# Attention scores in fp32 from four 32-row strips of the array, in place of stacked bf16 parts

## Chip, cores and metric

The kernel runs on one core of a Trainium2 chip. The metric is device time in microseconds (us); lower is better.

## What is computed

The reference is a two-layer network on x of 16 sequences x 512 positions x 128 channels: a gated convolution and a local-attention block, then a full-attention block gated by a soft mixture of experts. The change touches the full attention alone, with 16 heads of 8 channels:

```
q = apply_rope(proj(Wq, bq), rope)
k = apply_rope(proj(Wk, bk), rope)
v = apply_rope(proj(Wv, bv), rope)
scores = jnp.einsum('bhqd,bhkd->bhqk', q, k) / math.sqrt(hd)      # hd = 8
probs = jax.nn.softmax(scores, axis=-1)
out = jnp.einsum('bhqk,bhkd->bhqd', probs, v)
out = apply_rope(out, -rope)
x = x + (out @ Wo.T + bo) * silu(ffn)
```

## The kernel before

The full attention (class Full) is the last stage, from about 2356 us to the end. Every engine has its own method (sync, gpsimd, tensor, scalar, vector) with a program written out by hand; the engines meet at semaphores. TensorE takes its instructions in the written order, so one that waits holds all behind it.

A sequence b has 64 slots of one head and 128 keys each, slot = 8 x key + 4 x n + j, where j is one of four heads of a group. In a slot, `weigh` (L1464) multiplies the keys of a head with all its queries into one of PSUM banks 3 to 5, taken in turn, and ScalarE exponentiates the bank into h_pt (L1579). In the same slot `maximum` (L1449) multiplies 128 queries with all keys, for the next sequence, into one of banks 0 to 2 in turn, and VectorE reduces the bank to its negated row maximum (L1654). A bank is taken again three slots later, when its reader is done: `wait_ge(maxed, at - 2)` and `wait_ge(exp, at - 2)`. After each fourth slot `apply` (L1474) multiplies four heads' exponentials with the values in four 32-column tiles of the array. I call four slots with their apply a round; a sequence has 16.

Between these stand, at fixed slots, the projections of Q and K two sequences ahead (`heads`, L1431, four per sequence), those of V (`values`, L1438), four transposes of the result (`divide`), `flip_back`, the output projection (`project`, L1493) and two transposes of the maxima (`fold`, L1457). These share PSUM bank 6.

Q and K are fp32. They are split into three bf16 parts each (ScalarE casts L1555 and L1560, GpSimd subtractions L1354 and L1359), written to DRAM scratch three times over and read back as stacks of 72 rows, so that one bf16 matmul over 96 rows gives the score to nearly fp32 accuracy. The maxima go the same way: VectorE splits them into three parts (L1662 to L1671), and ScalarE's queue writes them out (L1566) and reads them back as rows 72 to 74 of Q against three rows of ones in K, so the matmul subtracts the maximum. The maxima of sequence 0 run alone, 64 slots ahead of the first weigh; VectorE blanks the stacks first (L1631, L1632).

```
def maximum(b, u):
    pe.wait_ge(self.maxed, at - 2)
    pe.e.matmul(ps[:, at % 3, :], QS[0:KR, k, h, 128 * qt:128 * qt + 128], KS[0:KR, k, h, :], ...)
```

Of the kernel before, what the change touches and what calls it, by code (L numbers as in the profile page):

```python
# [8 lines left out]
F32 = mybir.dt.float32  # L9
# [6 lines left out]
NB = 16  # L16
# [1220 lines left out]
class Full:  # L1237


    H, D, KR = 16, 8, 96  # L1240

    def __init__(self, k, c2, XT2, X1D, GD, QKD, MXD, ident, wqk_in, ones_in, none_in, wvT_in, woT_in, colb_in,
                 bvB_in, boB_in, rope_c, rope_t, out):
        self.k, self.XT2, self.X1D, self.GD, self.QKD, self.MXD = k, XT2, X1D, GD, QKD, MXD
        self.ident, self.ones_in, self.none_in, self.out = ident, ones_in, none_in, out
        self.ins = (wqk_in, wvT_in, woT_in, colb_in, bvB_in, boB_in, rope_c, rope_t)
        H, D, KR = self.H, self.D, self.KR
# [21 lines left out]
        self.QS, self.KS = sb("h_qs", [KR, 3, H, T], BF16), sb("h_ks", [KR, 3, H, T], BF16)  # L1269
        self.rot, self.part = sb("h_rot", [128, 2, T]), sb("h_part", [128, 3, T], BF16)  # L1270
# [3 lines left out]
        self.mx, self.mt, self.mp = sb("h_mx", [128, 2, 64]), sb("h_mt", [32, 128]), sb("h_mp", [32, 3, 128], BF16)  # L1274
# [6 lines left out]

    def stacked(self, lane, b):

        lane.wait_ge(self.qk_back[b % 3], self.qk_base[b % 3] + 48 * (b // 3 + 1))

    def sync(self, sp):
# [5 lines left out]
        def blank(j):  # L1292
            sp.wait_ge(self.blanked, 2 * j + 1)
            sp.e.dma_start(self.KS[72:75, j, :, :].rearrange("p h t -> p (h t)"), self.ones_in).then_inc(self.ones_put, 16)

        def other_parts(b, s):
            if b >= NB:
                return
            k, back = b % 3, self.qk_back[b % 3]
            sp.wait_ge(self.rested, 2 * b + s + 1)  # L1300
            sp.wait_ge(back, self.qk_base[k] + 48 * (b // 3))
            for n in range(3):
                to = self.QKD[k, s, :, n] if s == 0 else self.QKD[k, s, n]
                sp.e.dma_start(to.rearrange("a p t -> p a t"), self.part[:, :, :]).then_inc(self.qk_out[s], 16)
            sp.wait_ge(self.qk_out[s], 48 * (b + 1))
            sp.wait_ge(self.weighed, 64 * (b - 2))
            sp.wait_ge(self.blanked, 2 * k + 2)
            dst = (self.QS, self.KS)[s]
            sp.e.dma_start(dst[0:72, k, :, :].rearrange("p h t -> p (h t)"),
                           self.QKD[k, s].rearrange("m a (i h) t -> (m a i) (h t)", i=8)).then_inc(back, 16)  # L1310
            if s == 0:
                sp.e.dma_start(self.QS[72:75, k, :, :].rearrange("p h t -> p (h t)"), self.none_in).then_inc(back, 16)

        blank(0)
        other_parts(0, 0)
        other_parts(0, 1)
        blank(1)
        blank(2)
        other_parts(1, 0)
        other_parts(1, 1)  # L1320
        for b in range(NB + 1):
            k = b % 2
            other_parts(b + 2, 0)
            if b:
                sp.wait_ge(self.x1_put, b)
                sp.e.dma_start(self.out[b - 1].rearrange("(c p) h -> p c h", p=128),
                               self.X1[:, 1 - k]).then_inc(self.fin_out[1 - k], 16)
# [5 lines left out]
            other_parts(b + 2, 1)  # L1333
# [3 lines left out]
    def gpsimd(self, g):  # L1337
        rot, part, m4 = self.rot, self.part, self.m4
# [7 lines left out]
        def heads(b, s):  # L1346
            if b < NB:
                g.wait_ge(self.rotated, 4 * b + 2 * s + 2)
                g.e.tensor_tensor(rot[:, 0, :], rot[:, 0, :], rot[:, 1, :], ALU.add).then_inc(self.added, 1)  # L1349

        def first_part(b, s):
            if b < NB:
                g.wait_ge(self.part0, 2 * b + s + 1)
                g.e.tensor_tensor(rot[:, 1, :], rot[:, 0, :], part[:, 0, :], ALU.subtract).then_inc(self.rest, 1)  # L1354

        def other_parts(b, s):
            if b < NB:
# [610 lines left out]
```

## Time and profile before

| what | us |
|---|---|
| median of 3 runs (3356.18 to 3361.73) | 3359.78 |
| the profiled execution | 3354.31 |
| its span, first to last instruction | 3352.5 |
| full attention, first maximum to last weigh | 2411.6 to 3333.4 |

The profile shows one execution. "PE" is a TensorE matmul, "PEld" a weight load that can overlap it, DVE VectorE, ACT ScalarE, POOL GpSimd. A 512-column fp32 matmul shows as two records, each with a weight load. The granted clock is a share of TensorE's full 2.4 GHz.

### The profile page before, as it was taken

The numbers are of one execution on the slowest core, as the hardware profiler recorded it, in microseconds if no ns is written. First come the engines' busy times: TensorE is split into PE (matmuls) and PEld (weight loads), VectorE is DVE, ScalarE is ACT, GpSimd is POOL, SyncE is SP. The second block draws the span as 40 slices with busy tenths as digits, with TensorE's granted clock in tenths as the row PEclk, the third lists the DMA queues.
The fourth block names the chain that finished last, engine by engine and source line by source line (L and its number), as shares of the span: only waits on it lengthen the run. The fifth ranks groups of instructions, "written<-read, shape, count | busy, mean of one in ns | idle before, by whom it ended". The sixth has DMA issues, their size and how long they took to land.

```text
span 3352.5 us, 55638 instructions
## 1 busy us (share of the span) xinstructions
PE 2960.5 (88%) x20718; PEld 1613.8 (48%) x20844; DVE 2450.9 (73%) x5263; ACT 1785.3 (53%) x4719; POOL 1249.1 (37%) x1131
## 2 busy tenths in 40 slices
PE   5997899999798799999979499999399999999998
PEld 3993455556543355555634266666123333333332
DVE  7323888888486788888678566664598888888883
ACT  3112566666432366666622366665057676766676
POOL 0002887877200788878500111111113232323221
PEclk8657899999899799999999699999589999999999
DMA  5411111111100011111100211100343333333320
GB/s 141 107 31 67 23 24 24 34 24 35 30 1 20 12 24 35 24 25 33 35 7 0 60 39 38 38 26 10 89 108 107 97 107 97 107 97 107 97 78 14
DMA packets 166444, 173.61 MB, mean 52 GB/s; under 512 B 22619, under 2 KB 153989, under 8 KB 161669
## 3 DMA queue, kind: packets, MB, share of 16 engines
q1 hardware_dynamic: 159774, 166.86, 18.5%
q10 hardware_dynamic: 6400, 3.18, 0.4%
q8 instruction: 166, 2.72, 0.3%
q14 instruction: 104, 0.85, 0.1%
HBM read 85.34 MB, written 55.31 MB: 42 GB/s over the span
## 4 chain that ended last, share of the span: by engine, by line
PE 70%; DVE 13%; ACT 11%; issue 3%; DMA 2%; SPq 0%; POOL 0%; POOLq 0%; ACTq 0%; DVEq 0%
PE ps L475 7%; PE ps L1474 7%; PE ps L104 6%; PE ps L1449 6%; PE ps L1464 6%; ACT l_pm L554 5%; PE ps L500 4%; PE ps L510 3%; PE ps L485 3%; PE ps L263 3%; PE ps L759 3%; PE ps L765 2%; PE ps L771 2%; DVE h_mx L1654 2%; DVE l_nmx L629 2%
## 5 line engine op out<-in xcount | busy, mean ns | idle before, releaser
L1654 DVE TENSOR_REDUCE h_mx<-ps 128x1 f32<-128x512 f32 x1024 | 646.0, 681 | 74.1 <-PE ps L1449 74.1
L1579 ACT ACTIVATE h_pt<-ps 128x512 f32<-128x512 f32 x1024 | 549.3, 601 | 225.1 <-PE ps L1464 219.6
L554 ACT ACTIVATE l_pm<-ps,l_nmx 128x128 f32<-128x128 f32 x1024 | 366.8, 384 | 204.5 <-DVE l_nmx L629 204.5
L1449 PE MATMUL ps<-h_ks,h_qs 96*128 96x512 bf16 x1024 | 398.0, 391 | 38.0 <-DMA h_ks<-in_ones 23.9
L1464 PE MATMUL ps<-h_qs,h_ks 96*128 96x512 bf16 x1024 | 387.8, 384 | 6.2 <-ACT h_pt L1579 5.9
L461 POOL TENSOR_TENSOR l_t<-l_t 128x1024 f32<-128x1024 f32 x128 | 302.2, 2361 | 135.6 <-DVE l_t L620 135.6
L475 PE MATMUL ps<-l_wq,R 128*128 128x512 f32 x512 | 268.6, 651 | 59.6 <-DVE l_t L620 41.3
L429 POOL TENSOR_TENSOR l_pm<-l_pm,l_rc 128x1024 f32<-128x1024 f32 x128 | 243.2, 1900 | 146.2 <-DVE l_rc L652 146.1
L1474 PE MATMUL ps<-h_pt,h_va 128*32 128x512 f32 x2048 | 273.3, 606 | 0.0
L454 POOL TENSOR_TENSOR l_t<-l_t,l_inv 128x1024 f32<-128x1024 f32 x128 | 243.9, 1905 | 0.0
L1464 PEld LDWEIGHTS ps<-h_qs,h_ks 96*128 96x128 bf16 x1024 | 98.8, 98 | 283.4 <-ACT h_pt L1579 173.6
L612 DVE TENSOR_TENSOR l_t<-ps,l_tc 128x512 f32<-128x512 f32 x256 | 174.1, 680 | 83.1 <-PE ps L475 81.1
L554 ACT ACTIVATION_READ_ACCUMULATOR l_pm<-ps,l_nmx 128x1 f32 x1024 | 226.9, 222 | 0.0
L629 DVE TENSOR_REDUCE l_nmx<-ps 128x4 f32<-128x512 f32 x256 | 173.7, 686 | 56.5 <-PE ps L500 55.0
L104 PE MATMUL ps<-ident_s,l_t 128*128 128x128 f32 x1024 | 162.5, 287 | 58.7 <-ACT l_vt L583 56.0
L1349 POOL TENSOR_TENSOR h_rot<-h_rot 128x512 f32<-128x512 f32 x32 | 40.6, 1270 | 439.8 <-DVE h_rot L1638 439.8
L1449 PEld LDWEIGHTS ps<-h_ks,h_qs 96*128 96x128 bf16 x1024 | 100.7, 98 | 183.3 <-DVE h_mx L1654 93.9
L563 ACT ACTIVATE l_sq<-ps 128x512 f32<-128x512 f32 x128 | 76.7, 599 | 190.5 <-PE ps L475 190.5
L422 POOL MEMSET l_kt<- 128x512 f32 x2 | 1.1, 525 | 471.7 <-DMA s_scratch<-m_s 292.2
L620 DVE TENSOR_TENSOR l_t<-ps,l_ts 128x512 f32<-128x512 f32 x256 | 174.0, 680 | 0.0
L906 POOL TENSOR_TENSOR e_eb<-e_eb,e_rb 128x2048 f32<-128x2048 f32 x16 | 57.6, 3602 | 297.2 <-DVE e_rb L1187 297.2
L475 PEld LDWEIGHTS ps<-l_wq,R 128*128 128x128 f32 x512 | 93.5, 203 | 149.2 <-issue 88.6
(214 smaller groups left out, 6191.6 us busy)
## 6 DMA issues: line engine op xcount, KB each, us to landing
qk_scratch<-h_part SPq DMA_DIRECT2D x96, 384.0 KB, 3.5
h_qs<-qk_scratch SPq DMA_DIRECT2D x16, 1152.0 KB
h_ks<-qk_scratch SPq DMA_DIRECT2D x16, 1152.0 KB
c_w<-in_taps SPq DMA_DIRECT2D x32, 512.0 KB, 5.3
l_vs<-l_vt SPq DMA_DIRECT2D x32, 512.0 KB, 5.7
l_vs<-l_vt SPq DMA_DIRECT2D x32, 384.0 KB, 3.7
a_xin<-in_x SPq DMA_DIRECT2D x16, 256.0 KB, 5.6
s_scratch<-m_s SPq DMA_DIRECT2D x16, 256.0 KB, 2.0
```

What stands on the lines that cost most here:

```text
L104: ins_ = pe.e.transpose(out[:, 128 * c:128 * c + 128], ins(c), ident)
L429: g.e.tensor_tensor(self.PM[:, k], self.PM[:, k], bc(self.rc[:, k, :], (2, 128)), ALU.mult).then_inc(s["scaled"], 1)
L454: g.e.tensor_tensor(t, t, bc(self.inv[:, b % 2, 16 * c:16 * c + 16], (2, 64)), ALU.mult).then_inc(s["unit"], 1)
L461: g.e.tensor_tensor(t, t, self.T2[:, u % 2, :], ALU.add).then_inc(s["mixed"], 1)
L475: ins = pe.e.matmul(ps[:, h, :], R[:, b, c * 128:c * 128 + 128], WQ[:, h * 512:h * 512 + 512], start=True, stop=True)
L554: ins = a.e.activation(self.PM[:, k, w8, :], ps[:, 4 + half, 128 * (w8 % 4):128 * (w8 % 4) + 128], ACT.Exp, bias=self.nmx[:, k, w8:w8 + 1] ...
L629: v.e.tensor_reduce(self.nmx[:, i % 2, 4 * half:4 * half + 4], ps[:, 4 + half, :].rearrange("p (w t) -> p w t", t=128), AX, ALU.max, negat ...
L1449: pe.e.matmul(ps[:, at % 3, :], QS[0:KR, k, h, 128 * qt:128 * qt + 128], KS[0:KR, k, h, :], start=True, stop=True).then_inc(self.seen, 1)
L1464: pe.e.matmul(ps[:, 3 + at % 3, :], KS[0:KR, k, h, 128 * kt:128 * kt + 128], QS[0:KR, k, h, :], start=True, stop=True).then_inc(self.weigh ...
L1474: ins = pe.e.matmul(ps[32 * j:32 * j + 32, 7, :], self.VA[:, k, at:at + 32], self.PT[:, key % 2, j, n, :], start=(kt == 0), stop=(kt == 3) ...
L1579: a.e.activation(self.PT[:, key % 2, j, n, :], ps[:, 3 + at % 3, :], ACT.Exp, scale=1.0 / math.sqrt(8.0)).then_inc(self.exp, 1)
L1654: v.e.tensor_reduce(mx[:, b % 2, u:u + 1], ps[:, at % 3, :], AX, ALU.max, negate=True).then_inc(self.maxed, 1)
```

## The change

Q and K stay fp32 and are written once to scratch by SyncE. They come back as 8 rows per head at partitions 32j to 32j+7, for four groups of heads. Score matmuls take 8 rows (maximum) or 9 (weigh, with the maximum as ninth row of Q against a row of ones in K) of one 32-row strip, a head of each j per strip. Casts, subtractions, stacks and their blanks go. K is filled with ones once by GpSimd. A maximum's columns are permuted (`seat`) so that its strip is (slot + 2) % 4 while weigh's is slot % 4. The maxima run 52 slots ahead, not 64; fold moves from slots 3 and 35 to 14 and 47, the fold's DMAs from slots 9, 16, 41, 48 to 17, 22, 49, 54, and each fold comes back by four one-row DMAs on ScalarE's queue, not one. Both sequences' first projections now run before the first maxima. On SyncE the two gate loads now lead each turn and the output store stands before the last read-back.

```diff
-    H, D, KR = 16, 8, 96
+    H, D, LEAD = 16, 8, 52
-        self.QS, self.KS = sb("h_qs", [KR, 3, H, T], BF16), sb("h_ks", [KR, 3, H, T], BF16)
-        self.rot, self.part = sb("h_rot", [128, 2, T]), sb("h_part", [128, 3, T], BF16)
+        self.QS, self.KS = sb("h_qs", [128, 3, 4, T]), sb("h_ks", [128, 3, 4, T])
+        self.rot, self.HD = sb("h_rot", [128, 2, T]), sb("h_hd", [128, 2, T])
+    def seat(u):
+        j, qt, g = (u + 2) % 4, u // 4 % 4, u // 16
+        return j, g, qt, 32 * (g // 2) + 8 * j + 4 * (g % 2) + qt
...
+                for j in range(4):
+                    sp.e.dma_start(dst[32 * j:32 * j + 8, k, :, :].rearrange("p g t -> p (g t)"),
+                                   self.QKD[k, s, 32 * j:32 * j + 32, :].rearrange("(d g) t -> d (g t)", g=4)
+                                   ).then_inc(self.qk_back[k], 16)
...
+        g.e.memset(self.KS[:, :, :, :], 1.0).then_inc(self.ones, 1)
...
+            j, g, qt, _ = self.seat(u)
             pe.wait_ge(self.maxed, at - 2)
-            pe.e.matmul(ps[:, at % 3, :], QS[0:KR, k, h, 128 * qt:128 * qt + 128], KS[0:KR, k, h, :],
-                        start=True, stop=True).then_inc(self.seen, 1)
+            pe.e.matmul(ps[:, at % 3, :], QS[32 * j:32 * j + 8, k, g, 128 * qt:128 * qt + 128],
+                        KS[32 * j:32 * j + 8, k, g, :], start=True, stop=True).then_inc(self.seen, 1)
...
             pe.wait_ge(self.exp, at - 2)
-            pe.e.matmul(ps[:, 3 + at % 3, :], KS[0:KR, k, h, 128 * kt:128 * kt + 128], QS[0:KR, k, h, :],
-                        start=True, stop=True).then_inc(self.weighed, 1)
+            pe.e.matmul(ps[:, 3 + at % 3, :], KS[32 * j:32 * j + 9, k, g, 128 * kt:128 * kt + 128],
+                        QS[32 * j:32 * j + 9, k, g, :], start=True, stop=True).then_inc(self.weighed, 1)
...
-        for u in range(64):
+        for s in range(2):
+            heads(1, s, 0)
+            heads(1, s, 1)
+        for u in range(self.LEAD):
             if u == 36:
                 fold(0, 0)
-            maximum(0, u)
+            maximum(u)
...
                 if b < NB:
                     weigh(b, key, n, j)
-                    maximum(b + 1, slot)
+                    maximum(64 * b + slot + self.LEAD)
...
+                for j in range(4):
+                    a.e.dma_start(self.QS[32 * j + 8:32 * j + 9, b % 3, 2 * half:2 * half + 2, :].rearrange("p g t -> p (g t)"),
+                                  self.MXD[half, 8 * j:8 * j + 8, :].rearrange("(o r) t -> o (r t)", o=1)
+                                  ).then_inc(self.mx_back[half], 16)
...
-                v.step(v.e.tensor_copy(mp[:, 0, :], mt[:, :]))
-                v.settle()
-                v.step(v.e.tensor_tensor(mt[:, :], mt[:, :], mp[:, 0, :], ALU.subtract))
-                v.settle()
-                v.step(v.e.tensor_copy(mp[:, 1, :], mt[:, :]))
-                v.settle()
-                v.e.tensor_tensor(mp[:, 2, :], mt[:, :], mp[:, 1, :], ALU.subtract).then_inc(self.mp_put, 1)
+                v.e.tensor_copy(mt[:, half, :], ps[0:32, 6, 0:128]).then_inc(self.mt_put, 1)
```

## Rows read from the trace of the kernel before

**Rows 1.** The page: span, and TensorE's granted clock in 40 slices (tenths).

```profile
span 3352.5 us, 55638 instructions
PEclk8657899999899799999999699999589999999999
```

**Rows 2.** Busy time by stretch: maxima alone, one sequence, weighs alone (x: records).

```profile
core 0: us, PE busy (x) PEld busy (x) DVE busy (x) ACT busy (x) POOL busy (x), PEclk, DMA share, GB/s
2411.00:2455.00 44.00, 36.67 (x73) 8.44 (x74) 41.44 (x71) 3.75 (x5) 7.22 (x6) 0.66 0.39 110
2900.00:2955.00 55.00, 53.49 (x299) 18.79 (x292) 48.05 (x88) 38.10 (x74) 17.20 (x20) 1.00 0.37 104
3292.00:3334.00 42.00, 38.42 (x227) 10.69 (x229) 6.38 (x18) 36.42 (x71) 6.32 (x8) 1.00 0.07 20
```

**Rows 3.** Instructions of the score tiles: duration ns min/median/max, first and last start.

```profile
L1449 PE MATMUL ps<-h_ks,h_qs x1024: 377/379/634, 2411.6 to 3291.9; 96*128 96x512 bf16 x171
L1464 PE MATMUL ps<-h_qs,h_ks x1024: 377/379/634, 2455.0 to 3333.4; 96*128 96x512 bf16 x171
```

**Rows 4.** Timeline, TensorE: first weighs of sequences 8 and 9 (start, us, line).

```profile
2900.84 0.39 PE L1464 MATMUL ps<-h_qs,h_ks 96*128 96x512 bf16 x1
...
2956.77 0.39 PE L1464 MATMUL ps<-h_qs,h_ks 96*128 96x512 bf16 x1
```

**Rows 5.** Timeline: one round with nothing between, apply to apply.

```profile
3289.41 1.06 PE L1474 MATMUL ps<-h_pt,h_va 128*32 128x512 f32 x8
...
3290.41 0.39 PE L1464 MATMUL ps<-h_qs,h_ks 96*128 96x512 bf16 x1
3290.64 0.38 PE L1449 MATMUL ps<-h_ks,h_qs 96*128 96x512 bf16 x1
...
3290.84 2.06 ACT L1579 ACTIVATE h_pt<-ps 128x512 f32<-128x512 f32 x4 [0.88 <-PE ps L1464]
...
3291.06 2.48 DVE L1654 TENSOR_REDUCE h_mx<-ps 128x1 f32<-128x512 f32 x4 [0.29 <-PE ps L1449]
...
3291.80 0.10 PEld L1449 LDWEIGHTS ps<-h_ks,h_qs 96*128 96x128 bf16 x1 [0.20 <-DVE h_mx L1654]
3291.93 0.38 PE L1449 MATMUL ps<-h_ks,h_qs 96*128 96x512 bf16 x1
3292.24 0.16 PEld L1474 LDWEIGHTS ps<-h_pt,h_va 128*32 128x32 f32 x8 [0.35 <-issue]
```

**Rows 6.** Timeline: an fp32 matmul over the whole array, and its reader.

```profile
2901.71 1.02 PE L1431 MATMUL ps<-R,h_wa 128*128 128x512 f32 x2
...
2902.57 0.38 PE L1464 MATMUL ps<-h_qs,h_ks 96*128 96x512 bf16 x1
...
2902.77 0.75 DVE L1638 SCALAR_TENSOR_TENSOR h_rot<-ps,h_cb,h_rc 128x512 f32<-128x512 f32 x1
```

**Rows 7.** Timeline, local attention: fp32 in 64x64 tiles, then the whole array.

```profile
635.18 0.86 PEld L500 LDWEIGHTS ps<-l_kt,l_qt 64*64 64x64 f32 x32 [0.42 <-issue]
635.18 1.10 PE L500 MATMUL ps<-l_kt,l_qt 64*64 64x128 f32 x32
...
636.22 1.12 PE L516 MATMUL ps<-l_wq,R 128*128 128x512 f32 x2
```

**Rows 8.** Busy time by stretch, L267 alone (32-row fp32 tiles, 48 columns).

```profile
130.00:130.80 0.80, 0.80 (x13) 0.80 (x12) 0.50 0.00 0
```

**Rows 9.** Timeline: start of the full attention.

```profile
2356.60 1.10 POOL L1339 MEMSET h_va<- 128x1198 f32 x1 [35.10 <-DMA g_scratch<-e_go]
...
2364.21 2.05 PE L1431 MATMUL ps<-R,h_wa 128*128 128x512 f32 x2 [11.22 <-DMA h_rt<-in_rope_t]
...
2373.66 2.08 PE L1431 MATMUL ps<-R,h_wa 128*128 128x512 f32 x2 [7.40 <-DVE h_rot L1638]
2375.77 0.75 DVE L1638 SCALAR_TENSOR_TENSOR h_rot<-ps,h_cb,h_rc 128x512 f32<-128x512 f32 x1 [2.17 <-PE ps L1431]
2376.57 0.50 PEld L1431 LDWEIGHTS ps<-R,h_wa 128*128 128x128 f32 x2 [2.42 <-DVE h_rot L1638]
```

More of the change, by code:

```diff
@@ L1290, in sync @@
             sp.e.dma_start(dst, src).then_inc(self.w, 16)
[L1292 to L1312, printed above, removed]
@@ L1321, in sync @@
+        for b in range(2):
+            heads_out(b, 0)
+            heads_out(b, 1)
+            heads_back(b, 0)
+            heads_back(b, 1)
         for b in range(NB + 1):
             k = b % 2
[L1323 to L1327, printed above, removed]
             if b < NB:
@@ L1517, in tensor @@
                     heads(b + 2, 0, 0)
-                if slot == 3:
-                    fold(b, 1)
                 if slot == 5:
@@ L1523, in tensor @@
                     divide(b - 1, 3)
+                if slot == 14:
+                    fold(b, 1)
                 if slot == 21 and b:
@@ L1533, in tensor @@
                     heads(b + 2, 1, 1)
-                if slot == 35:
-                    fold(b + 1, 0)
                 if slot == 36:
@@ L1539, in tensor @@
                     divide(b, 1)
+                if slot == 47:
+                    fold(b + 1, 0)
                 if slot == 58:
@@ L1701, in vector @@
         values(0)
-        blank(1)
-        blank(2)
-        for u in range(64):
-            if u == 6:
-                heads(1, 0, 0)
-            if u == 10:
-                heads(1, 0, 1)
-            if u == 28:
-                heads(1, 1, 0)
-            if u == 32:
-                heads(1, 1, 1)
+        for s in range(2):
+            heads(1, s, 0)
+            heads(1, s, 1)
+        for u in range(self.LEAD):
             if u == 36:
                 fold(0, 0)
-            maximum(0, u)
+            maximum(u)
         for b in range(NB + 1):
@@ L1719, in vector @@
                     heads(b + 2, 0, 0)
-                if slot == 3:
-                    fold(b, 1)
                 if slot == 5:
@@ L1725, in vector @@
                     divide(b - 1, 3)
+                if slot == 14:
+                    fold(b, 1)
                 if slot == 22:
@@ L1733, in vector @@
                     heads(b + 2, 1, 1)
-                if slot == 35:
-                    fold(b + 1, 0)
                 if slot == 36:
@@ L1741, in vector @@
                     gate(b)
+                if slot == 47:
+                    fold(b + 1, 0)
                 if slot == 58:
@@ L1744, in vector @@
                 if b < NB:
-                    maximum(b + 1, slot)
+                    maximum(64 * b + slot + self.LEAD)
 def program(nc, x, w_in, b_in, taps, bab, w_out, b_out, wqkv, q_scale, k_scale, wo, ln_g, ln_b, w1, b1, w2, b2,
             wqk, bqk, wvT, bv, woT, bo, gamma_x, gamma_slot, slots, e_w1, e_w2,
-            ident, identb, masks, trig, rope_t, rope_c, ones, none, out):
+            ident, identb, masks, trig, rope_t, rope_c, out):
     with ExitStack() as ctx:
```

185 lines of the change are left out of this document (70 added, 115 removed).

## Prediction, made before the change was run

> **What bounds the kernel now.** I read the page first for the span and the clock [rows 1], then the busy time of the last stage in three stretches [rows 2], then the first and last start of the score matmuls [rows 3], then single rounds. The reader is to see in [rows 2] that in a sequence TensorE is busy 53.5 of 55 us at full clock, VectorE 48.1, ScalarE 38.1, GpSimd 17.2, the DMA engines 0.37: TensorE bounds, VectorE is next. Two weighs 64 slots apart give a sequence of 2956.77 - 2900.84 = 55.93 us [rows 4]; first to last weigh is 3333.4 - 2455.0 = 878.4 us [rows 3]. A round with nothing in it takes 3292.24 - 3289.41 = 2.83 us [rows 5]: six scores from 3290.64 to 3291.93, so 0.215 each and 1.72 for eight; 1.00 from the apply to the next weigh; and 0.094 lost between the last score's 0.215 and the apply. That last gap, the change from one shape of tile to another, I call the drain, 0.09.
>
> In the same round is the loop that matters here. The maximum that starts at 3290.64 is read from 3291.06, 0.42 later; its reduce lets a weight load go at 3291.80, 0.74 after its own start. So a bank's turn is 0.42 + 0.74 = 1.16 us of a 2.83 us round. It is short enough to hide.
>
> **The score matmuls.** The same 2048 scores become fp32. A full fp32 matmul of 512 columns holds the array 2902.57 - 2901.71 = 0.86 us, and its reader starts 2902.77 - 2901.71 = 1.06 after it [rows 6]. Fewer rows don't shorten it: 32-row fp32 tiles of 48 columns take 0.08 us a record at half clock (ten in 0.80 us; 13 touch the stretch) [rows 8], so 0.04 at full clock and 0.43 for 512 columns, and two records make 0.86 again. What saves the change is that tiles overlap. In the local attention 32 records of 128 columns in 64x64 tiles take from 635.18 to 636.22 with both drains [rows 7]; one after the other they would need 32 x 0.43 / 4 = 3.44. So two row halves and two column halves run at once, in fp32, and I take four row strips to do the same: four scores in 0.86, as much work per us as bf16's 4 x 0.215. TensorE's work thus stays; what grows is the time from start to reader, 0.42 to 1.06.
>
> Two prices come on top. After a change of tiles, or after a wait, an fp32 weight load of 128 columns isn't hidden: two records that follow the 64x64 tiles span 1.12 [rows 7] where two in a stream span 1.02 [rows 6], 0.10 more. And each drain now stands between strips and everything else, the projections and transposes too, which had the scores' shape before.
>
> **The round.** I walk the queue, time 0 at the end of an apply. Drain to 0.09; weigh, maximum, weigh, maximum start in four strips, with 0.10 for weights; strips are free at 1.05. The first maximum's reader starts at 0.09 + 0.10 + 1.06 = 1.25, its bank is free at 1.25 + 0.74 = 1.99. Third weigh and third maximum go at 1.05, but the fourth maximum needs the first one's bank: there are three banks and four maxima in a round, and the apply stands behind it in the queue. So it starts at 1.99, waits 0.10 for weights, ends at 2.95; drain to 3.04; the apply takes 1.00 less a drain, 0.91, to 3.95. A plain round is **3.95 where it was 2.83**, and a bank's turn, not TensorE's work, is what ends last. VectorE's four reduces, 2.48 in a row [rows 5], fit into it.
>
> What else stands in a round partly fits into its wait. Between second and third slot (four transposes at slots 10, 26, 58, the fold at 14) it is free: a transpose is one record of 128 columns, 0.43 / 4 = 0.11, four are 0.43, and at 1.05 + 0.09 + 0.10 + 0.43 + 0.09 = 1.76 the array is back before 1.99. A projection there (slot 2) returns at 2.20: +0.2. At a round's start (28, and V's at 36, eight records of 128 columns) it costs itself with drain and weights, twice +1.05. Where it parts a pair from its other half, strips stand empty: slot 5 +1.05; slots 21, 22, 23 with a transpose, a projection and the output projection, four drains and three separate pairs, +4.0; the fold at 47 +0.2. Sum: 16 x 3.95 + 0.2 + 2 x 1.05 + 1.05 + 4.0 + 0.2 = **70.8 us per sequence**, for 55.93.
>
> From first to last weigh: sequence 0 has no output projection (67); 13 x 70.8 = 920; sequence 14 has no projections left (66); the last, mostly weighs alone, is bound by ScalarE's banks in the same way, about 3.86 a round, 62 to its last weigh. Together 1115, against 878: **+237 us**.
>
> **What goes.** Per sequence four casts on ScalarE, four subtractions on GpSimd, four operations in each of two folds on VectorE: these engines are not late in a 55 us sequence [rows 2] and less so in 71. I cost them at nothing; TensorE's queue covers them. Were that cover gone, VectorE's saving would be worth up to its idle 7 us a sequence. The DMA share falls from 0.37; no score in the steady stretch waits for a transfer, and Q and K are read two sequences ahead, so nothing. ScalarE issues three more DMAs per fold, behind which exponentials queue, about as long as the casts that go; 0. On SyncE's queue the gate loads, now ahead of Q's write and read-back, wait for an output finished in the turn before, and the store, now ahead of K's read-back, for one finished near slot 30; Q and K are due at slot 12 of the next turn; 0. GpSimd's sum now waits for the scratch write of a sequence earlier; 0. The later fold leaves ten slots (8 us or more) to bring the maxima back; 0, and a few us a sequence if that were late.
>
> **The start.** Weights land at 2364.21; a projection there costs 2376.57 - 2373.66 = 2.91, matmul and reader in turn, at half clock [rows 9]. Nine steps now run before the maxima, the last projection's matmul ending about 2364.2 + 8 x 2.91 + 2.1 = 2389.6, for 2411.6 [rows 3, 9], since blanks, casts and stacks are gone. GpSimd's fill of K, 6144 elements at 1.10 / 1198 each, is 5.6 us from 2356.6 and ends before the weights land. Then 52 maxima alone: a bank's turn is 1.06 + 0.10 + 0.74 = 1.9 at full clock, 0.63 a maximum; at half clock 1.06 and 0.10 double, 0.95. The clock in that stretch was mixed, 0.66 [rows 2]; I take the middle, 41 us (33 to 50). First weigh near 2431, for 2455.0: **-24** (-15 to -32). The stretch after the last weigh stays.
>
> **Sum.** 3354.3 (profiled execution, span 3352.5 and 1.8 around it) + 237 - 24 = 3567; the median of the runs lies 5.5 above the profiled one, so **3573 us**, 6% slower.
>
> The Trainium skill, TensorE: Matmul & The Clock Gate, Measured speedup vs the span model, gives four 32-row tiles of 512 columns 3.07 times the speed of one, not 4. No row here has four row strips. By it four scores would take 1.12 us, 0.16 more than my 0.96 with weights, and two such groups in each of 256 rounds add some 80 us: about 3650.
>
> **Bounds.** If weights are hidden after all, a round loses two times 0.10 and a sequence some 4 us: -65, with the better start 3500. If drains into and out of strips are twice the 0.09 (58 a sequence), +83; if the last of four strips is seen 0.15 later (bf16 to fp32 in four banks at once has no row here), +75. The same walk for the kernel before, 16 x 2.83 and 7.4 for what stands between, gives 52.7 of 55.93; 3.2 us short again would be +51. With 20 below for a coarse walk: 3480 to 3760.
>
> **Rivals.** (1) **The clock falls.** Before, maxima alone, each waiting for a reduce, ran at 0.66; weighs alone, waiting about once a round, at 1.00 [rows 2]. New rounds wait once too, for the fourth maximum, which speaks for 1.00. At half clock a round would take 0.09 + 0.20 + 2.12 + 0.74 + 0.20 + 1.72 + 0.09 + 1.82 = 7.0 and a sequence some 126; if the stage spent half of its time so, 91 on average: +20 x 16, about 3890. Chance 0.09. (2) **Strips don't overlap**, so that the change doesn't do what it says: 128 scores x 0.86 + 16 x 1.1 + 7.4 = 135 us a sequence, +79 x 16, about 4600. Against it [rows 7], where halves do overlap. Chance 0.04. (3) **Faster: one pass.** If an fp32 matmul of 8 or 9 rows streams its columns once, not four times, T instead of 0.86 enters a round twice: 0.09 + 0.10 + T + 0.20 + 0.74 + 0.10 + T + 0.09 + 0.91 = 2.23 + 2T, below 2.83 for T under 0.30. At T = 0.215 a round is 2.66 and a sequence some 3 us shorter: -45, the start -32, about 3285. [Rows 8] speak against it. Chance 0.05.
>
> **How the numbers follow.** The forecast has 0.82, the rivals 0.09, 0.04 and 0.05. The range 3480 to 3760 holds nearly all of the first and a little of the clock's. About 0.2% is what a measurement of this kernel can tell from no change. Slower: 0.82 + 0.09 + 0.04 = 0.95 less 0.02 for cases between forecast and third rival, so 0.93; within 0.2% 0.02; faster 0.05.
>
> **What would show it.** In the new profile: score records of 592 ns or more, four starting within some 20 ns; plain rounds near 3.95 with TensorE idle ahead of each fourth maximum until VectorE's reduce; sequences of 66 to 75 us; VectorE's share of the stage down from 0.87 to about 0.65; first weigh near 2431; almost no DMA share. Wrong if sequences stay at 56 (a bank's turn is hidden where I have it in the open), if records are shorter, or if the clock row shows halves in the stage.

## The result, and the profile after

The changed kernel takes 4401.78 us (median of 4 runs, 4396.38 to 4415.33) where the kernel before, on the same chip, takes 3359.78 (median of 3): a ratio of 1.311 (95% interval 1.3069 to 1.315). That is slower, as forecast, but by 1042 us instead of some 210, and far beyond the upper end of 3760. The profiled execution has a span of 4394.6 us. A fourth run of the kernel before, 3963.97 us in a slower state of the chip, is left out.

From the page of the kernel after: the granted clock in 40 slices, and the three groups that matter (busy us, mean ns of one, idle time ahead and what ended it). They answer to [rows 1, 3].

```profile
PEclk8579999999999999989997555555555555555555
...
L1440 PE MATMUL ps<-h_ks,h_qs 8*128 8x512 f32 x2048 | 1221.4, 1087 | 1.0 <-DVE h_mx L1614 1.0
L1455 PE MATMUL ps<-h_qs,h_ks 9*128 9x512 f32 x2048 | 1213.9, 1086 | 5.4 <-ACT h_pt L1556 5.4
L1614 DVE TENSOR_REDUCE h_mx<-ps 128x1 f32<-128x512 f32 x1024 | 672.8, 688 | 967.2 <-PE ps L1440 966.8
```

The clock row tells most of it. Before, its second half holds nines with a dip where the full attention starts. After, it is a row of fives from that start to the end. A score record has a mean of 1087 ns where the prediction had 592 at full clock, and VectorE, which was busy 48.1 of 55 us [rows 2], stands idle 967 us in all for score matmuls.

Next the busy time by stretch, with the columns of [rows 2]: maxima alone, then a sequence.

```profile
2388.80:2438.10 49.30, 48.27 (x105) 24.04 (x105) 32.06 (x52) 1.28 (x1) 1.26 (x1) 0.50 0.20 27
2919.00:3041.00 122.00, 122.00 (x438) 36.50 (x438) 49.28 (x81) 39.16 (x70) 12.61 (x16) 0.53 0.08 16
```

TensorE counts as busy 122 of 122 us and is granted 0.53 of its clock; before, it was busy 53.5 of 55 at 1.00. VectorE's 49.3 and ScalarE's 39.2 us a sequence are about what they were, spread over twice the time. The first and last start of the scores, for [rows 3], and first weighs of two sequences, for [rows 4]:

```profile
L1440 PE MATMUL ps<-h_ks,h_qs x2048: 585/1056/1218, 2388.8 to 4282.0; 8*128 8x512 f32 x187
L1455 PE MATMUL ps<-h_qs,h_ks x2048: 585/1056/1218, 2438.2 to 4373.3; 9*128 9x512 f32 x187
```

```profile
3286.61 1.22 PE L1455 MATMUL ps<-h_qs,h_ks 9*128 9x512 f32 x1
3410.72 1.22 PE L1455 MATMUL ps<-h_qs,h_ks 9*128 9x512 f32 x1
```

The shortest record, 585 ns, is the full-clock one; the median, 1056, is at half clock. This sequence takes 3410.72 - 3286.61 = 124.1 us; others take 121.7. First to last weigh is 4373.3 - 2438.2 = 1935.1 us where it was 878.4 [rows 3]: the whole loss (+1057) lies there, and the start gives back 2455.0 - 2438.2 = 16.8.

A round with nothing in it, for [rows 5] (timeline of TensorE and of the first reduce):

```profile
3315.97 1.94 PE L1465 MATMUL ps<-h_pt,h_va 128*32 128x512 f32 x8
3317.83 1.22 PE L1455 MATMUL ps<-h_qs,h_ks 9*128 9x512 f32 x1
3317.84 1.22 PE L1440 MATMUL ps<-h_ks,h_qs 8*128 8x512 f32 x1
3317.85 1.22 PE L1455 MATMUL ps<-h_qs,h_ks 9*128 9x512 f32 x1
3317.85 1.22 PE L1440 MATMUL ps<-h_ks,h_qs 8*128 8x512 f32 x1
...
3319.98 1.29 DVE L1614 TENSOR_REDUCE h_mx<-ps 128x1 f32<-128x512 f32 x2 [3.12 <-PE ps L1440]
...
3320.73 1.22 PE L1440 MATMUL ps<-h_ks,h_qs 8*128 8x512 f32 x1
...
3322.73 1.08 PE L1465 MATMUL ps<-h_pt,h_va 128*32 128x512 f32 x4
```

From apply to apply it is 3322.73 - 3315.97 = 6.76 us. Four records start within 0.02 us, so the strips do run together. The first maximum waits 3319.98 - 3317.84 = 2.14 us for its reader, twice the 1.06 of [rows 6], and the fourth maximum starts 0.75 after that reader began. Every term of the walk is there, TensorE's at double length. Rival 1 gave 7.0 for this round and 126 for such a sequence.

What stands just before the clock rises can be read too. In the sequence from 3410.72 (121.7 us) it is 1.00 for two short stretches, in the one before (124.1 us) for one. One of them on the timeline, and the clock around it:

```profile
3468.74 1.94 PE L1465 MATMUL ps<-h_pt,h_va 128*32 128x512 f32 x8
3470.61 2.08 PE L1421 MATMUL ps<-R,h_wa 128*128 128x512 f32 x2
3472.61 0.72 PE L1455 MATMUL ps<-h_qs,h_ks 9*128 9x512 f32 x1
```

```profile
3466.00:3472.60 6.60, 6.60 (x22) 1.61 (x20) 2.84 (x6) 1.93 (x4) 0.00 (x0) 0.50 0.00 0
3472.70:3476.10 3.40, 3.40 (x22) 1.21 (x24) 3.00 (x5) 2.07 (x4) 1.27 (x1) 1.00 0.12 42
3476.20:3486.30 10.10, 10.10 (x44) 4.26 (x40) 3.25 (x6) 2.28 (x5) 0.00 (x0) 0.50 0.64 114
```

TensorE counts as busy all the time in each of the three. What differs is that a projection over all 128 rows of the array has run just before the second. In its wake the clock is 1.00, and among 8-row scores it is at 0.50 again. The other such stretch, from 3486.4, begins behind V's projection (L1428), over all rows as well. That is a hint and no more: three other projections of Q and K in this sequence (at 3412.74, 3420.64 and 3453.76), just as long, are followed by no rise. So the theory to test was: **what this clock follows is how many of the array's rows the work uses, not how long TensorE counts as busy.** The rival was that the waits of the new rounds, once a round for the fourth maximum, pull it down.

### The profile page after: what moved, and what is told of

Same layout as the page of the kernel before. It is cut to its first block, busy times and chain, and to the rows that moved or that the text cites. A ratio compares the mean times of both kernels' runs of the same rounds, so it can differ in the third digit from the quotient of the medians.

```text
span 4394.6 us, 59547 instructions
## 1 busy us (share of the span) xinstructions
PE 4056.9 (92%) x22766; PEld 1905.7 (43%) x22892; DVE 2438.0 (55%) x5129; ACT 1787.7 (41%) x4655; POOL 1180.7 (27%) x1068
## 4 chain that ended last, share of the span: by engine, by line
PE 81%; ACT 8%; DVE 7%; issue 3%; DMA 1%; SPq 0%; POOL 0%; POOLq 0%; ACTq 0%; DVEq 0%
PE ps L1455 20%; PE ps L1465 10%; PE ps L1440 7%; PE ps L104 6%; PE ps L475 5%; ACT l_pm L554 3%; PE ps L500 3%; PE ps L1421 3%; PE ps L510 3%; PE ps L263 2%; PE ps L485 2%; PE ps L759 2%; PE ps L765 2%; PE ps L771 2%; DVE l_nmx L629 2%
## 5 line engine op out<-in xcount | busy, mean ns | idle before, releaser
L1440 PE MATMUL ps<-h_ks,h_qs 8*128 8x512 f32 x2048 | 1221.4, 1087 | 1.0 <-DVE h_mx L1614 1.0
L1455 PE MATMUL ps<-h_qs,h_ks 9*128 9x512 f32 x2048 | 1213.9, 1086 | 5.4 <-ACT h_pt L1556 5.4
L1614 DVE TENSOR_REDUCE h_mx<-ps 128x1 f32<-128x512 f32 x1024 | 672.8, 688 | 967.2 <-PE ps L1440 966.8
L1455 PEld LDWEIGHTS ps<-h_qs,h_ks 9*128 9x128 f32 x2048 | 359.3, 301 | 570.5 <-issue 330.9
L1465 PE MATMUL ps<-h_pt,h_va 128*32 128x512 f32 x2048 | 487.4, 1045 | 0.0
L1440 PEld LDWEIGHTS ps<-h_ks,h_qs 8*128 8x128 f32 x2048 | 370.5, 301 | 155.1 <-issue 131.3
L1357 POOL TENSOR_TENSOR h_hd<-h_rot 128x512 f32<-128x512 f32 x32 | 40.5, 1265 | 966.9 <-DVE h_rot L1597 966.9
L1465 PEld LDWEIGHTS ps<-h_pt,h_va 128*32 128x32 f32 x2048 | 51.1, 138 | 368.8 <-issue 368.8
L680 DVE TENSOR_REDUCE l_ss<-l_sq 128x16 f32<-128x1024 f32 x128 | 155.0, 1211 | 1.8 <-ACT l_sq L575 1.1
L104 PEld LDWEIGHTS ps<-ident_s,l_t 128*128 128x128 f32 x1024 | 110.2, 142 | 99.0 <-ACT l_vt L583 78.2
```

The lines of the kernel that those rows point to most:

```text
L104: ins_ = pe.e.transpose(out[:, 128 * c:128 * c + 128], ins(c), ident)
L1440: pe.e.matmul(ps[:, at % 3, :], QS[32 * j:32 * j + 8, k, g, 128 * qt:128 * qt + 128], KS[32 * j:32 * j + 8, k, g, :], start=True, stop=Tru ...
L1455: pe.e.matmul(ps[:, 3 + at % 3, :], KS[32 * j:32 * j + 9, k, g, 128 * kt:128 * kt + 128], QS[32 * j:32 * j + 9, k, g, :], start=True, stop ...
L1465: ins = pe.e.matmul(ps[32 * j:32 * j + 32, 7, :], self.VA[:, k, at:at + 32], self.PT[:, key % 2, j, n, :], start=(kt == 0), stop=(kt == 3) ...
L1614: v.e.tensor_reduce(mx[:, b % 2, column:column + 1], ps[:, at % 3, :], AX, ALU.max, negate=True).then_inc(self.maxed, 1)
```

## The experiments

**The same instructions with the strips filled.** QS starts as zeros, KS as ones, as before; the row of maxima moves from row 8 of a strip to row 31, and the scores take 31 and 32 rows of a strip instead of 8 and 9. Zero rows of Q add nothing to a score. The count of records, the waits and the engines' order stay.

```diff
+        g.e.memset(self.QS[:, :, :, :], 0.0).then_inc(self.ones, 1)
...
-            pe.e.matmul(ps[:, at % 3, :], QS[32 * j:32 * j + 8, k, g, 128 * qt:128 * qt + 128],
-                        KS[32 * j:32 * j + 8, k, g, :], start=True, stop=True).then_inc(self.seen, 1)
+            pe.e.matmul(ps[:, at % 3, :], QS[32 * j:32 * j + 31, k, g, 128 * qt:128 * qt + 128],
+                        KS[32 * j:32 * j + 31, k, g, :], start=True, stop=True).then_inc(self.seen, 1)
...
-            pe.e.matmul(ps[:, 3 + at % 3, :], KS[32 * j:32 * j + 9, k, g, 128 * kt:128 * kt + 128],
-                        QS[32 * j:32 * j + 9, k, g, :], start=True, stop=True).then_inc(self.weighed, 1)
+            pe.e.matmul(ps[:, 3 + at % 3, :], KS[32 * j:32 * j + 32, k, g, 128 * kt:128 * kt + 128],
+                        QS[32 * j:32 * j + 32, k, g, :], start=True, stop=True).then_inc(self.weighed, 1)
...
-                    a.e.dma_start(self.QS[32 * j + 8:32 * j + 9, b % 3, 2 * half:2 * half + 2, :].rearrange("p g t -> p (g t)"),
+                    a.e.dma_start(self.QS[32 * j + 31:32 * j + 32, b % 3, 2 * half:2 * half + 2, :].rearrange("p g t -> p (g t)"),
```

> The changed kernel with strips filled: maxima multiply 31 rows of a strip and weighs 32, the rows added being zeros of Q against ones of K, the row of maxima moved from row 8 to row 31. Instructions, waits and columns are the same. Theory A, the clock follows how many rows of the array a matmul uses: granted clock near 1.00 in the stage, sequences of 71 us as walked for full clock, some 3570 us. Theory B, the clock falls because strips wait for their banks, or because matmuls overlap: nothing changes, 0.52 and 122 us a sequence, 4400 us.

Measured: 3602.34 us (two runs, 3593.05 and 3611.63), 1.0721 times the kernel before (1.0648 to 1.0794). The prelude of maxima, the stretch from sequence 0 to the last, and one sequence:

```profile
2391.00:2441.00 50.00, 48.97 (x106) 24.13 (x107) 32.16 (x52) 1.28 (x1) 1.26 (x1) 0.50 0.20 27
2454.00:3570.00 1116.00, 1111.42 (x6678) 379.90 (x6675) 723.23 (x1224) 609.26 (x1109) 185.94 (x238) 1.00 0.13 26
2800.00:2871.40 71.40, 71.40 (x434) 24.46 (x430) 48.06 (x81) 38.48 (x70) 12.62 (x16) 1.00 0.15 28
```

The clock is 1.00 for 1116 us on end, and the loss falls from 1042 to 240 us: some 800 us are the price of the rows left unused. The waits for banks are all still there, so the rival falls: by themselves they don't pull the clock down. This run also lays the walk bare at the clock for which it was made. The timeline of a plain round:

```profile
3029.81 1.07 PE L1466 MATMUL ps<-h_pt,h_va 128*32 128x512 f32 x8
3030.80 0.69 PE L1456 MATMUL ps<-h_qs,h_ks 32*128 32x512 f32 x1
3030.81 0.69 PE L1441 MATMUL ps<-h_ks,h_qs 31*128 31x512 f32 x1
...
3031.77 0.59 PE L1456 MATMUL ps<-h_qs,h_ks 32*128 32x512 f32 x1
...
3032.00 2.60 DVE L1615 TENSOR_REDUCE h_mx<-ps 128x1 f32<-128x512 f32 x4 [1.32 <-PE ps L1441]
...
3032.75 0.69 PE L1441 MATMUL ps<-h_ks,h_qs 31*128 31x512 f32 x1
...
3033.80 1.07 PE L1466 MATMUL ps<-h_pt,h_va 128*32 128x512 f32 x8
```

From apply to apply it is 3.99 us (walk 3.95). The strips are free for the third weigh after 3031.77 - 3030.80 = 0.97 (walk 0.96); the first maximum is read after 1.19 (walk 0.10 + 1.06); the fourth maximum starts 0.75 after that (walk 0.74 and weights). Two first weighs of sequences on the same timeline, and the tile's row with first and last weigh:

```profile
3013.59 0.69 PE L1456 MATMUL ps<-h_qs,h_ks 32*128 32x512 f32 x1
...
3085.04 0.69 PE L1456 MATMUL ps<-h_qs,h_ks 32*128 32x512 f32 x1
```

```profile
L1456 PE MATMUL ps<-h_qs,h_ks x2048: 585/589/1217, 2441.0 to 3571.9; 32*128 32x512 f32 x187
```

A sequence takes 71.45 us (walk 70.8), and first to last weigh 1130.9 (walk 1115).

**The kernel before with 11 rows.** If rows count, then the old bf16 kernel without strips must fall too when it uses few. This kernel takes rows 64 to 74 of the stacks and leaves the products of the other rows out.

```diff
-            pe.e.matmul(ps[:, at % 3, :], QS[0:KR, k, h, 128 * qt:128 * qt + 128], KS[0:KR, k, h, :],
+            pe.e.matmul(ps[:, at % 3, :], QS[64:75, k, h, 128 * qt:128 * qt + 128], KS[64:75, k, h, :],
...
-            pe.e.matmul(ps[:, 3 + at % 3, :], KS[0:KR, k, h, 128 * kt:128 * kt + 128], QS[0:KR, k, h, :],
+            pe.e.matmul(ps[:, 3 + at % 3, :], KS[64:75, k, h, 128 * kt:128 * kt + 128], QS[64:75, k, h, :],
```

> The kernel before with score matmuls over 11 rows (64 to 74 of the stacks) in place of 96; it leaves out 64 rows of products, so its scores are others. bf16, one strip, nothing overlaps, columns and waits as before. Theory A (rows): the clock falls towards 0.5 and a sequence goes from 56 us to somewhere between 70 and 101 (16 half-clock rounds of 8 x 0.43 + 0.18 + 1.82 and twice 7.4): 3600 to 4080 us. Theory B (waits or overlap of strips): clock 1.00, 56 us a sequence, some 3360 us.

Measured: 4070.9 us (one run); sequences of 96 to 105 us, where 70 to 101 was expected. One of them:

```profile
2858.90:2964.20 105.30, 105.30 (x307) 26.74 (x303) 53.55 (x89) 42.80 (x74) 17.20 (x20) 0.50 0.19 54
```

That is half clock, in bf16, with one tile at a time and the old order. Neither fp32 nor the overlap of strips is needed for it.

**The kernel before with 32 rows** (rows 64 to 95, the products of the other 64 left out) asks where the change of level lies.

```diff
-            pe.e.matmul(ps[:, at % 3, :], QS[0:KR, k, h, 128 * qt:128 * qt + 128], KS[0:KR, k, h, :],
+            pe.e.matmul(ps[:, at % 3, :], QS[64:KR, k, h, 128 * qt:128 * qt + 128], KS[64:KR, k, h, :],
...
-            pe.e.matmul(ps[:, 3 + at % 3, :], KS[0:KR, k, h, 128 * kt:128 * kt + 128], QS[0:KR, k, h, :],
+            pe.e.matmul(ps[:, 3 + at % 3, :], KS[64:KR, k, h, 128 * kt:128 * kt + 128], QS[64:KR, k, h, :],
```

> The kernel before with score matmuls over 32 rows (64 to 95 of the stacks) in place of 96; it leaves out 64 rows of products. bf16, one strip at a time. Theory A1, what counts is how much of the whole array is used: 32 rows lie nearer to 11 than to 96, the clock still falls at least in part, 3500 to 4070 us. Theory A2, what counts is whether a strip that is used is full: clock 1.00, 56 us a sequence, some 3360 us.

Measured: 3487.61 us (one run), between the times of the two theories, with both levels in it:

```profile
2499.00:3212.00 713.00, 698.93 (x3729) 217.48 (x3731) 606.01 (x1101) 482.28 (x915) 213.76 (x249) 1.00 0.35 99
3212.00:3393.00 181.00, 181.00 (x537) 46.72 (x538) 91.88 (x155) 74.30 (x128) 23.48 (x28) 0.50 0.13 36
```

The clock is full for 713 us with sequences of 57.6 us, then, at 3212, half for 181 us, with a whole sequence of 105.3. The scores are the same in both. What stands before the fall is on the timeline: the one long idle time of the first stretch. ScalarE waits 3.63 us for a DMA of the maxima, the exponentials stand behind it, and TensorE waits 2.89 us for them. The kernel before has the same wait at the same place, 3.28 us long, and falls to 0.50 as well. But its scores over 96 rows are back at 1.00 within some 6 us. First this kernel, then the kernel before, then its clock behind the wait:

```profile
3210.73 2.06 ACT L1579 ACTIVATE h_pt<-ps 128x512 f32<-128x512 f32 x4 [3.63 <-DMA mx_scratch<-h_mp]
3211.38 0.39 PE L1464 MATMUL ps<-h_qs,h_ks 32*128 32x512 bf16 x1 [2.89 <-ACT h_pt L1579]
```

```profile
3173.34 0.61 PE L1464 MATMUL ps<-h_qs,h_ks 96*128 96x512 bf16 x1 [3.28 <-ACT h_pt L1579]
```

```profile
3173.40:3178.90 5.50, 5.50 (x17) 1.30 (x18) 2.08 (x3) 2.93 (x6) 0.00 (x0) 0.50 0.02 3
3180.00:3190.00 10.00, 9.59 (x59) 3.37 (x55) 8.49 (x17) 6.64 (x13) 0.00 (x0) 1.00 0.00 0
```

With 32 rows full clock lasted until such a wait, and the scores did not bring it back as those over 96 rows did; it came back at 3393, right behind V's projection (3390.96 to 3393.04). So waits are not out of the account where few rows are in use. This is one event, and no run takes the wait away.

**Only the weighs filled.** The edit of the first experiment without its change to the maxima, which keep 8 rows: do few-row matmuls pull the clock down when others between them use all rows?

```diff
-            pe.e.matmul(ps[:, 3 + at % 3, :], KS[32 * j:32 * j + 9, k, g, 128 * kt:128 * kt + 128],
-                        QS[32 * j:32 * j + 9, k, g, :], start=True, stop=True).then_inc(self.weighed, 1)
+            pe.e.matmul(ps[:, 3 + at % 3, :], KS[32 * j:32 * j + 32, k, g, 128 * kt:128 * kt + 128],
+                        QS[32 * j:32 * j + 32, k, g, :], start=True, stop=True).then_inc(self.weighed, 1)
```

> The changed kernel in fp32 with weighs over 32 filled rows, and maxima over 8 as in the changed kernel. Theory, the clock follows the rows in use: between the changed kernel (0.52, 122 us a sequence) and the one with both filled (1.00, 71.4 us); with more than half of the score rows back, 71 to 100 us a sequence, 3600 to 4050 us. Rival, the maxima's few rows alone hold it down: 122 us, 4400 us.

Measured: 3612.35 us (one run), at the low end of what was expected. That few rows in the maxima alone hold the clock down is refuted.

```profile
2444.00:2532.00 88.00, 88.00 (x397) 29.43 (x400) 48.57 (x80) 37.11 (x68) 6.31 (x8) 0.70 0.10 19
2819.00:2890.00 71.00, 71.00 (x430) 24.14 (x422) 48.06 (x81) 38.49 (x70) 12.61 (x16) 1.00 0.15 28
```

Sequence 0 runs at a mean of 0.70; the one shown after it at 1.00, and its 71.44 us are those of the first experiment. The tile's row:

```profile
L1456 PE MATMUL ps<-h_qs,h_ks x2048: 585/589/1218, 2444.3 to 3591.2; 32*128 32x512 f32 x187
```

From first to last weigh it takes 3591.2 - 2444.3 = 1146.9 us, 16 more than the first experiment's 1130.9, which is what sequence 0 loses: 88.7 here; there, from its first weigh at 2441.0 to 3013.59, the start of sequence 8, less seven times 71.45, 72.4.

**Is it the bank's turn that makes a full-clock round 3.99 us?** On top of the first experiment, the reduces and exponentials read 256 of the 512 columns. The rest of maxima and weights is left out; the exponential's scale is made tiny and PT preset, so that the values stay finite.

```diff
-            a.e.activation(self.PT[:, key % 2, j, n, :], ps[:, 3 + at % 3, :], ACT.Exp,
-                           scale=1.0 / math.sqrt(8.0)).then_inc(self.exp, 1)
+            a.e.activation(self.PT[:, key % 2, j, n, 0:256], ps[:, 3 + at % 3, 0:256], ACT.Exp,
+                           scale=1e-6).then_inc(self.exp, 1)
...
-                v.e.tensor_reduce(mx[:, b % 2, column:column + 1], ps[:, at % 3, :], AX, ALU.max,
+                v.e.tensor_reduce(mx[:, b % 2, column:column + 1], ps[:, at % 3, 0:256], AX, ALU.max,
```

> The kernel with filled strips (31 and 32 rows), whose readers take half of a bank: reduce and exponential see 256 of 512 columns, the other half of the exponentials stays 1, and the exponent is scaled down to stay finite. TensorE's program, strips and drains are the same. Theory bank's turn (the walk of the prediction): reader's part of a turn goes from 0.74 to about 0.47, a plain round from 3.95 to 3.68, a sequence from 71.4 to some 67, the kernel from 3602 to some 3530 us. Rival, the round is TensorE's own work with drains and weight loads: no change, 3602 us.

Measured: 3538.68 us, 1.0542 times before (1.0512 to 1.0572). A reduce falls to 0.41 us (timeline of VectorE):

```profile
2995.82 0.41 DVE L1617 TENSOR_REDUCE h_mx<-ps 128x1 f32<-128x256 f32 x1
```

A plain round takes 3.73 instead of 3.99: the reduce's 0.27, once a round, although VectorE was idle a third of the time. A sequence takes 68.23 for 71.45. The reader's length lies in the open in each round, as the walk says.

**Are the strips or fp32 the price?** On top of the first experiment, Q, K and the row of maxima become one bf16 part (the lower parts are left out): same strips, same drains, same order, one pass for fp32's several.

```diff
-        self.QS, self.KS = sb("h_qs", [128, 3, 4, T]), sb("h_ks", [128, 3, 4, T])
-        self.rot, self.HD = sb("h_rot", [128, 2, T]), sb("h_hd", [128, 2, T])
+        self.QS, self.KS = sb("h_qs", [128, 3, 4, T], BF16), sb("h_ks", [128, 3, 4, T], BF16)
+        self.rot, self.HD = sb("h_rot", [128, 2, T]), sb("h_hd", [128, 2, T], BF16)
...
-        self.mx, self.mt = sb("h_mx", [128, 2, 64]), sb("h_mt", [32, 2, 128])
+        self.mx, self.mt = sb("h_mx", [128, 2, 64]), sb("h_mt", [32, 2, 128], BF16)
```

> The kernel with filled strips, but Q, K, scratch and maxima in one bf16 part: it leaves out the lower parts, so scores are coarse. A score is one record and one pass. Theory of the walk: fp32's time from start to reader is the cost, not the strips. With 0.42 to the reader and 0.215 on the strip a plain round is 0.10 + 0.42 + 0.74 + 0.22 + 0.09 + 0.91 = 2.48, a sequence 50 to 53 us, the kernel some 3255 us (3230 to 3300), clock 1.00. Rival, the strips' drains and exposed weight loads cost as much: sequences over 60 us, above 3420 us.

Measured: 3233.38 us, 0.9633 times before (0.96 to 0.9665), sequences of 49.8 us:

```profile
2775.70:2825.50 49.80, 44.53 (x306) 13.32 (x302) 46.14 (x82) 37.06 (x70) 12.62 (x16) 1.00 0.10 28
```

With short records the strips are a gain: TensorE is busy 44.5 us a sequence where it was 53.5 of 55 [rows 2]. What costs in the change is fp32's time from start to reader, and the clock.

**The other parts of the change in the old kernel.** The kernel before, with its bf16 stacks, gets the 52-slot lead, the projections ahead of the maxima, the first blank ahead of the wait for weights, and the later folds with their DMAs (at slots 18, 24, 50 and 55).

```diff
+    H, D, KR, LEAD = 16, 8, 96, 52
...
-                if slot == 3:
+                if slot == 14:
                     fold(b, 1)
...
-                if slot == 35:
+                if slot == 47:
                     fold(b + 1, 0)
...
+        blank(0)
         v.wait_ge(self.w, 784)
-        blank(0)
...
-        for u in range(64):
+        for u in range(self.LEAD):
...
-                    maximum(b + 1, slot)
+                    maximum(64 * b + slot + self.LEAD)
```

> The kernel before with the other parts of the change alone: maxima 52 slots ahead with the folds moved, both first projections before the first maximum, the first blank ahead of the wait for weights. Scores stay bf16 stacks over 96 rows. Expected: first weigh from 2455 to about 2438, the end loses some 3 us of it, sequences 56 us, the kernel 14 us faster (8 to 20), 3346 us. Rival, the start is bound by the read-back of the stacks: under 5 us.

Measured: 3366.88 us, 1.0026 times before (1.0014 to 1.0038): a little slower, where a gain of 14 us was expected. The start did what was expected: from the first projection to the first weigh 2447.7 - 2374.2 = 73.5 us for 2455.0 - 2364.2 = 90.8. (The first projection itself came 10 us later in this execution.) But a sequence in the steady stretch takes 57.80 us for 55.93. The waits of TensorE's weight loads (who waits for whom: us in total, times, longest) over some five sequences, first of this kernel, then of the kernel before:

```profile
PEld ps L1450 <- DVE h_mx L1650: 32.3, 53, 1.8
```

```profile
PEld ps L1449 <- DVE h_mx L1654: 18.4, 55, 0.9
```

The maxima wait 14 us longer in five sequences, with single waits of up to 1.8 us. The timeline shows where. TensorE stands idle twice in a sequence, each time for a maximum whose bank is not yet reduced, because the reduce stands behind a fold's five operations on VectorE (copy, casts and subtractions, 2665.26 to 2666.59 and 2690.72 to 2693.23):

```profile
2667.32 0.39 PE L1450 MATMUL ps<-h_ks,h_qs 96*128 96x512 bf16 x1 [1.13 <-DVE h_mx L1650]
2693.96 0.39 PE L1450 MATMUL ps<-h_ks,h_qs 96*128 96x512 bf16 x1 [1.33 <-DVE h_mx L1650]
```

Together that is 2.46 us a sequence. In the kernel before the only such idle time over 0.3 us is one of 0.45. So the folds at their new places account for most of the 1.87 us lost. Lead and fold slots weren't tried apart in this kernel.

**Two bf16 parts in filled strips.** What the runs so far point to: strips, all rows, one pass. Each strip holds three groups of 8 rows, high by high, high by low and low by high, zeros up to row 30, and the maxima as one bf16 row. GpSimd makes the parts, and SyncE brings back twelve pieces of 8 rows for each projection. Lead and folds as in the change.

```diff
-        self.rot, self.HD = sb("h_rot", [128, 2, T]), sb("h_hd", [128, 2, T])
+        self.rot, self.HD = sb("h_rot", [128, 2, T]), sb("h_hd", [128, 2, 2, T], BF16)
...
-                g.e.tensor_tensor(self.HD[:, s, :], rot[:, 0, :], rot[:, 1, :], ALU.add).then_inc(self.added, 1)
+                g.step(g.e.tensor_tensor(self.HD[:, s, 0, :], rot[:, 0, :], rot[:, 1, :], ALU.add))
+                g.settle()
+                g.step(g.e.tensor_tensor(rot[:, 0, :], rot[:, 0, :], rot[:, 1, :], ALU.add))
+                g.settle()
+                g.e.tensor_tensor(self.HD[:, s, 1, :], rot[:, 0, :], self.HD[:, s, 0, :], ALU.subtract).then_inc(self.added, 1)
...
+                    for m, a in enumerate(((0, 0, 1), (0, 1, 0))[s]):
+                        at = 32 * j + 8 * m
+                        sp.e.dma_start(dst[at:at + 8, k, :, :].rearrange("p g t -> p (g t)"),
+                                       self.QKD[k, s, a, 32 * j:32 * j + 32, :].rearrange("(d g) t -> d (g t)", g=4)
```

> Filled strips with Q and K in two bf16 parts: rows 0 to 23 of a strip hold high x high, high x low and low x high, row 31 one bf16 part of the maximum (a constant per query cancels in the softmax), rows between are zeros of Q. GpSimd makes the parts (three operations per projection for one), SyncE reads them back with twelve 8-row DMAs per projection for four. One pass per score, as with one part. Theory of the walk: as the run with one bf16 part, sequences of 50 us, 3233 to 3250 us. Rival, the extra parts or DMAs come late for a sequence: 53 us and more, over 3280 us.

Measured: 3236.9 us (median of 4), **0.9643 times the kernel before** (0.9626 to 0.9661), faster than both kernels of this case. First the tile's row, then a sequence:

```profile
L1462 PE MATMUL ps<-h_qs,h_ks x1024: 376/385/629, 2428.3 to 3221.9; 32*128 32x512 bf16 x171
```

```profile
2775.70:2825.50 49.80, 44.54 (x303) 13.28 (x303) 46.16 (x82) 37.05 (x71) 17.42 (x20) 1.00 0.15 44
```

First to last weigh is 793.6 us for 878.4, and the start comes 26.7 earlier. VectorE, busy 46.2 of 49.8 us, is now the busiest engine.

**The same with a lead of 64** and the folds where the kernel before has them asks whether the loss with bf16 stacks lay in these two.

```diff
-    H, D, LEAD = 16, 8, 52
+    H, D, LEAD = 16, 8, 64
...
-                if slot == 14:
+                if slot == 3:
                     fold(b, 1)
...
-                if slot == 47:
+                if slot == 35:
                     fold(b + 1, 0)
```

> The same with the maxima 64 slots ahead again and the folds and their DMAs at the slots of the kernel before. If folds that stand four slots behind their last maximum are what made the kernel before with the early start lose 1.9 us a sequence, sequences fall by up to 2 us, the first weigh comes 7 us later and the end 3 us earlier: some 3215 us. If the sequence is bound elsewhere: 3240 us or 5 more.

Measured: 3259.17 us, 0.9717 times before (0.9695 to 0.974): 22 us worse than with 52, and above both expectations. Twelve more maxima stand ahead of the first weigh (2440.6 for 2428.3), and a sequence takes 50.93 us for 49.82.

```profile
2850.30:2901.20 50.90, 45.20 (x306) 13.36 (x302) 46.39 (x82) 36.96 (x70) 17.44 (x20) 1.00 0.15 43
```

So in strips a lead of 52 with the late folds is the better one, also within a sequence, and the 1.87 us that this pair costs with stacks is not a price that it always has. In strips a fold is one copy on VectorE, not five operations, which fits the waits seen with stacks. Why the sequence gets 1.1 us longer here stays open.

## Why the prediction was wrong, point by point

**The step that failed** is the clock, in rival 1, and with it the chance: "weighs alone, waiting about once a round, at 1.00 [rows 2]. New rounds wait once too, for the fourth maximum, which speaks for 1.00." The matmuls of [rows 2] use 96 rows of the array, those of the change 8 and 9 in each strip. I took waits as what the clock follows and carried 1.00 over from rows that differ in just what mattered. So every TensorE term of the walk was priced at full clock, and was measured at half: a plain round 6.76 us for 3.95, a sequence 121.7 to 124.1 for 70.8. With the waits kept and the rows filled the clock is 1.00; with the old order and 11 rows it is 0.50. The rival had 0.09 and was priced for half of the stage (about 3890). Its own half-clock figures, 7.0 a round and 126 a sequence, against 6.76 and 124.1 measured, over 16 sequences give 55 x 16 = 880 us on top of the forecast, about 4450, which is near 4402. So the price was in the text, but neither the chance nor the range was led by it.

The sentence "Wrong if ... the clock row shows halves in the stage" is the one that came true. No row that I showed could have settled it. [Rows 8] has 32-row tiles with TensorE busy 0.80 of 0.80 us at 0.50, which I used for the length of a record and not for the clock beside it. But just before them matmuls over all 128 rows ran at 0.50 too, in the kernel before, with TensorE busy 4.70 of 4.70 us (timeline, then the stretch):

```profile
123.65 4.90 PE L263 MATMUL ps<-Z,c_w 128*128 128x64 f32 x22
```

```profile
123.70:128.40 4.70, 4.70 (x23) 4.66 (x22) 1.29 (x2) 0.18 (x1) 0.00 (x0) 0.50 0.81 198
```

So rows in use are what told full clock from half clock among the score matmuls; they are not all that counts. What holds 0.50 in that early stage wasn't tried.

**The rest of the walk holds at the clock for which it was made.** In the kernel with filled strips: round 3.99 (3.95), sequence 71.45 (70.8), strips free after 0.97 (0.96), first to last weigh 1130.9 (1115), VectorE's share 48.06 / 71.4 = 0.67 (about 0.65). Its profiled execution, 3593.1 us, is 26 above the 3567 of the sum: 16 from the sequences and 10 from the start. That a bank's turn is what a round waits for is shown by the shorter readers, which take 0.26 off a round, as much as they take off a reduce.

**The start** came out at 2388.8 for the first maximum (2389.6 worked out) and 2438.2 for the first weigh (2431, with 33 to 50 us for the 52 maxima). The stretch was at 0.50 throughout, so the end of 50 was the true one. It is at 0.50 with 31 rows as well (2391 to 2441, first experiment), so there few rows are not shown as the cause. Each of those maxima waits for a reduce, as they did before at 0.66 [rows 2]; what those waits do to the clock there wasn't tried.

**Strips overlap** (rival 2 falls), and the shortest records of 8 and 9 rows are as long as those of 31 and 32, 585 ns (rival 3 falls). The Trainium skill, TensorE: Matmul & The Clock Gate, Measured speedup vs the span model, gives four row tiles of 512 columns 3.07 times the speed of one; here four fp32 scores free the strips after 0.97 us, weights and all, where a single one holds the array 0.86 [rows 6]. The measurement doesn't show that rule in this kernel, and the some 80 us that the estimate by it would have added are not there: the sequences together are 16 us longer than the walk.

**What goes** was put at nothing, and nothing here speaks against it, though no run tried it alone: VectorE and ScalarE were not late before and are less so after. The DMA share of a sequence fell from 0.37 to 0.08 (0.15 at full clock, with filled strips), and that it gains nothing fits: those sequences have the length of the walk, which gave it nothing.

## What to carry to other kernels

Before a matmul is cut down to few rows, look for the granted clock at that height, not only for the length of a record, and try it where no trace has it: here a busy TensorE with 8 and 9 rows of each strip in use ran at half clock, and rows of zeros, which left a record as long as it was, brought full clock back. Price a change of the number format in the loop from a matmul's start to its reader and back to the bank, as well as in the engine's work: with three banks to four matmuls the longer fp32 record cost a microsecond a round, while the same strips in bf16 made the kernel 3.6% faster. And when a rival's full price is several times the forecast's, work it out for the whole stage.

## What the runs showed of the hardware that was not expected

- Among the score matmuls the clock followed the rows in use, not the time in which TensorE counts as busy: 8 and 9 rows of each strip, busy 122.0 of 122.0 us, 0.53; 31 and 32 rows, the same instructions, 1.00 for 1116 us; 11 rows in bf16 0.50. Zeros in the filling rows of Q were enough. It is not rows alone: matmuls over all 128 rows, busy 4.70 of 4.70 us, ran at 0.50 in an early stage of the kernel before.
- Not all matmuls have to be filled: with weighs of 32 rows between 8-row maxima a sequence took 71.44 us from the second one on, at 1.00 in the one shown.
- A kernel with 32 rows in use, one tile at a time, held 1.00 for 713 us, fell to 0.50 right behind an idle time of TensorE of 2.89 us and stayed there for 181 us. With 96 rows the clock was back some 6 us after a wait of 3.28 us. That the wait decided it is not shown.
- Four fp32 matmuls in four 32-row strips start within 0.02 us of each other and free the strips after 0.97 us.
